# Attention: the 32-column matmul sets of a unit in three blocks instead of four

### What is the reference?

```python
q = (query @ Wq + bq).reshape(B, Nq, H, D).transpose(0, 2, 1, 3)     # B=4, Nq=1024, H=16, D=32
k = (key_value @ Wk + bk).reshape(B, Nkv, H, D).transpose(0, 2, 1, 3)  # Nkv=2048
v = (key_value @ Wv + bv).reshape(B, Nkv, H, D).transpose(0, 2, 1, 3)
attn = jnp.einsum('bhqd,bhkd->bhqk', q, k) * scale
attn = jnp.clip(attn, -CLAMP, CLAMP)
attn = jax.nn.softmax(attn, axis=-1)
x = jnp.einsum('bhqk,bhkd->bqhd', attn, v).reshape(B, Nq, Cq)
return x @ Wo + bo
...
x = x + jnp.tanh(g_xattn[0]) * _L0_xattn_ref(_layernorm(x, axis=-1), ctx_768, ...)
x = x + jnp.tanh(g_ffn[0]) * _L0_ffn_ref(_layernorm(x, axis=-1), ...)
```

### What does the change do?

The two sets that fold and add the sums become one block at the end of the step before, the first value block moves from the middle of a step to the end of an earlier one, and the transposes follow it. The steps now run: value block and transposes at the end of step 0, none in step 1, the second value block in the middle of step 2, the fold block at the end of step 3. ScalarE's copies move with them, and the ring of banks is turned to match.

```diff
-    TURN, KEYS, PV, SUMS, FOLD = 5, 6, (9, 10), 11, 12
+    TURN, KEYS, PV, FOLD = 4, 6, (8, 10), 11
...
-        return 4 + ((KVT + 1) * lane + kv + 1 + (kv >= KVT - 2)) % RING
+        return 4 + ((KVT + 1) * lane + kv + 1 + (kv >= KVT - 4)) % RING
...
-        return 4 + ((KVT + 1) * lane - 2) % RING
+        return 4 + ((KVT + 1) * lane - 4) % RING
...
-                if kv:
-                    need(pe, exp_done, KVT * unit + kv - 2 + (kv >= KVT - 2))
+                if kv == KVT - 2:
+                    if not isinstance(unit, int) or unit + 1 < UNITS:
+                        pe.wait_ge(row_copied, unit + 2)
+                else:
+                    need(pe, exp_done, KVT * unit + kv - 2 + (kv in (KVT - 4, KVT - 3)))
...
-                need(pe, exp_done, KVT * unit - 4)
+                need(pe, exp_done, KVT * unit - 6)
...
-            def fold_values(base, slot):
-
-                unit, lane, r = unit_at(base, slot, SUMS)
+            def fold(base, slot):
+
+                unit, lane, r = unit_at(base, slot, FOLD)
                 if unit is None or r:
                     return
                 pe.wait_ge(partial_done, unit + 1)
+                pe.wait_ge(gp_added, GP_ADDS * (unit + 1))
                 pe.matmul(ps[0:D, 7, :], A["fold"][:, :], partial[:, :], start=True, stop=True)
                 for g in range(1, 4):
-                    mm = pe.matmul(ps[D * g:D * (g + 1), 7, :], ones[:, :], probT[lane % 2][:, KVT - 5 + g, :],
-                                   start=True, stop=False)
-                mm.then_inc(partial_read, 1)
-
-            def last_sums(base, slot):
-                unit, lane, r = unit_at(base, slot, FOLD)
-                if unit is None or r:
-                    return
-                pe.wait_ge(gp_added, GP_ADDS * (unit + 1))
+                    pe.matmul(ps[D * g:D * (g + 1), 7, :], ones[:, :], probT[lane % 2][:, KVT - 5 + g, :],
+                              start=True, stop=False)
                 for g, tile in ((1, probT[lane % 2][:, KVT - 1, :]), (2, gp_sum[lane % 2][:, 0, :]),
...
                 keys(base, slot, 1)
-                values(base, slot, PV[0], (0, 1))
                 values(base, slot, PV[1], (2, 3))
-                fold_values(base, slot)
-                last_sums(base, slot)
-                turn_maxima(base, slot)
                 scores(base, slot, 2)
                 keys(base, slot, 2)
                 scores(base, slot, 3)
                 keys(base, slot, 3)
+                values(base, slot, PV[0], (0, 1))
+                turn_maxima(base, slot)
+                fold(base, slot)
...
-                need(act, partial_read, unit)
+                need(act, fold_done, unit)
...
                 copy_partial(base, slot)
+                exps(base, slot, 2)
+                exps(base, slot, 3)
                 copy_maxima(base, slot)
                 gather(base, slot)
-                exps(base, slot, 2)
-                exps(base, slot, 3)
```

More of the change, by code:

```diff
@@ L602, in attend @@
         partial_done = sem("partial_done")
-        partial_read = sem("partial_read")
         fold_done = sem("fold_done")
```

### What did one profiled run look like?

How to read it: one execution, slowest core, us unless ns; L and a number is a source line. 1 busy time by engine, 2 the same in 40 slices (tenths; PEclk the granted TensorE clock), 3 DMA queues, 4 the chain that set the end, 5 groups by cost and what they waited for, 6 DMA issues and landing times. The chain is left out here.

```text
span 3302.5 us, 51612 instructions
## 1 busy us (share of the span) xinstructions
PE 3096.9 (94%) x15941; PEld 1905.8 (58%) x15941; DVE 1998.2 (61%) x2788; ACT 1558.6 (47%) x2847; POOL 1911.2 (58%) x897
## 2 busy tenths in 40 slices
PE   6799979999999999999999999999564999999999
PEld 5588854444444444444444444444243788888887
DVE  8766657666766666676666667666387333333332
ACT  2222217766766777676677667677321211111111
POOL 4655538888888888888888888888453100000000
PEclk9899979999999999999999999999777999999999
DMA  4556672222221222222122222211485000000000
GB/s 165 203 193 216 213 246 63 59 58 58 58 55 47 52 58 58 58 58 53 47 54 58 58 58 58 54 46 38 147 256 166 1 26 26 26 26 26 26 13 13
DMA packets 142094, 263.25 MB, mean 80 GB/s; under 512 B 16960, under 2 KB 57920, under 8 KB 134720
## 3 DMA queue, kind: packets, MB, share of 16 engines
q1 hardware_dynamic: 141344, 253.82, 27.1%
q10 hardware_dynamic: 672, 8.39, 0.8%
HBM read 168.84 MB, written 93.32 MB: 79 GB/s over the span
## 5 line engine op out<-in xcount | busy, mean ns | idle before, releaser
L868 DVE TENSOR_REDUCE at_half_max<-ps 128x1 f32<-128x1024 f32 x1024 | 1210.0, 1221 | 555.1 <-PE ps L683 548.2
L632 POOL TENSOR_TENSOR at_gp_sum<-at_gp_sum,at_probT 128x1024 f32<-128x1024 f32 x512 | 1218.6, 2380 | 42.1
L806 ACT ACTIVATE at_probT<-ps 128x512 f32<-128x512 f32 x2048 | 1071.1, 601 | 159.8 <-PE ps L702 139.0
L683 PE MATMUL ps<-at_k_stack,at_q_stack 96*128 96x512 f32 x2048 | 877.3, 430 | 27.2 <-DMA at_k_stack<-kT_hi 17.8
L702 PE MATMUL ps<-at_q_stack,at_k_stack 98*128 98x512 f32 x2048 | 808.2, 396 | 1.4 <-ACT at_probT L806 1.1
L683 PEld LDWEIGHTS ps<-at_k_stack,at_q_stack 96*128 96x128 f32 x2048 | 389.8, 191 | 465.5 <-DVE at_half_max L868 383.2
L741 PE MATMUL ps<-at_probT,at_v_head 128*32 128x512 f32 x4096 | 492.5, 598 | 0.9 <-ACT at_probT L806 0.9
L627 POOL TENSOR_TENSOR at_gp_sum<-at_probT 128x1024 f32<-128x1024 f32 x128 | 304.2, 2377 | 316.4 <-ACT at_probT L806 316.4
L702 PEld LDWEIGHTS ps<-at_q_stack,at_k_stack 98*128 98x128 f32 x2048 | 390.2, 191 | 70.1 <-ACT at_probT L806 7.1
L1392 POOL TENSOR_TENSOR ff_x_in<-ff_x_in,ff_b_half 128x2048 f32<-128x2048 f32 x8 | 36.8, 4604 | 601.5 <-DVE ff_x_in L1414 601.5
L1377 ACT ACTIVATE ff_y<-ps,ff_b_t 128x512 f32<-128x512 f32 x128 | 88.2, 689 | 612.9 <-PE ps L1340 612.9
(11 more groups left out here) (154 smaller groups left out, 3867.9 us busy)
## 6 DMA issues: line engine op xcount, KB each, us to landing
at_k_stack<-kT_hi SPq DMA_DIRECT2D x128, 256.0 KB, 4.9
kT_hi<-kv_k_hi SPq DMA_DIRECT2D x16, 1024.0 KB, 4.2
kT_lo<-kv_k_lo SPq DMA_DIRECT2D x16, 1024.0 KB, 6.5
v_heads<-kv_v_out SPq DMA_DIRECT2D x16, 1024.0 KB, 5.7
at_q_stack<-qT_hi SPq DMA_DIRECT2D x128, 128.0 KB, 3.3
at_k_stack<-kT_lo SPq DMA_DIRECT2D x64, 256.0 KB, 4.3
at_v_head<-v_heads SPq DMA_DIRECT2D x64, 256.0 KB, 5.1
kv_c_in<-in_ctx_dram SPq DMA_DIRECT2D x16, 768.0 KB, 7.2
```

Source lines behind the costliest of these rows:

```text
L632: pool.tensor_tensor(gp_sum[lane % 2][:, :, :], gp_sum[lane % 2][:, :, :], pairs[:, 2 * i + 2:2 * i + 4, :], ALU.add).then_inc(gp_added, 1)
L683: mm = pe.matmul(ps[:, n, :], q_stack[buf][0:PARTS, rows], k_stack[buf][0:PARTS, BANK * n:BANK * (n + 1)], start=True, stop=True)
L806: act.activation(probT[lane % 2][:, kv, :], src, ACT.Exp).then_inc(exp_done, 1)
L868: dve.tensor_reduce(dst, src, AX_X, ALU.max).then_inc(max_done, 1)
```

### What were the times without the change?

| what | value |
|---|---|
| time, median of 3 | 3310.26 us (3308.72 to 3312.94) |
| profiled execution: time, span | 3304.32 us, 3302.5 us |
| TensorE busy from 1000 to 1500 us | 498.17 of 500.00 us |
| granted TensorE clock there, share of full speed | 1.00 |
| VectorE, ScalarE, GpSimd busy there | 346.52, 350.10, 410.72 us |
| GpSimd adds, one after another | 4 in 9.76 us |
| ScalarE exponentials, one after another | 4 in 2.06 us |
| starts of seven neighbouring score and key matmuls, first and last | 1319.13 us, 1320.54 us |
| starts of the first two matmuls behind a block | 1318.79 us, 1319.13 us |
| starts of three neighbouring matmuls, the second a score that waits | 1325.71, 1326.07, 1326.41 us |

### What happened to the run time?

Change in run time: +0.89%.

The changed kernel takes 3339.61 us (median of four, 3336.19 to 3342.53) against 3309.49 us before (3307.76 to 3312.94): ratio 1.0089, 95% interval 1.0072 to 1.0107. It is slower by 30 us, 0.9%. The profiled execution took 3340.62 us (span 3338.8 us). From 1000 to 1500 us the granted TensorE clock was 1.00, as before.

The account below looks back on a forecast made before the run. TensorE was taken to bound the attention loop at 14.38 us a unit; 0.80 us lost against 0.55 us saved gave +0.25 us, 32 us over 128 units, less about 1 us at the tail: 3341 us, range 3318 to 3354.

Parts of the forecast that it names:

- saved in all, with no wait for VectorE: Attention loop, per unit: joined sets, one block entry and exit fewer and a vanished score wait together save 0.55 us.
- the wait for VectorE that the kernel before had: Score waiting behind the split of the maxima: lost 0.23 us a unit, gone once the split falls under the fold block.
- two sets joined, one entry into a block and exit fewer: TensorE's blocks, per unit: joining two single sets saves 0.13 us, one entry and exit fewer saves 0.19 us.
- two single sets as one block: Fold and sums sets on TensorE: as one block they take 1.86 us, like the value block, saving 0.13 us.
- lost to two waits and restarts: Third half step of two stretches a unit: waits 0.30 us and restarts for 0.10 us, 0.80 us in all.
- net: Per unit of the attention loop: losses less savings give +0.25 us, 32 us over 128 units.
- TensorE sets the time, and what matters is when VectorE answers, not how full it is: Attention loop: TensorE takes 14.38 us a unit almost without idle time; VectorE is far from full, its answer time matters.
- VectorE would release the banks 2.29 us behind the block: Third half step: VectorE starts 1.01 us behind the block, score follows 1.28 us later; its turn comes at 1.99 us.
- A wait costs 0.10 us more to restart: TensorE behind each late score of a third half step: 0.10 us to restart on top of the 0.30 us wait.
- ScalarE and GpSimd keep up: Attention loop: ScalarE's four exponentials take about 2.1 us, GpSimd about 12.2 of 14.38 us a unit; neither holds TensorE.
- The end of the loop is about 1 us shorter: Tail after the last unit: half a step shorter, about 1 us less in all.
- The strongest other side: VectorE's reductions answer in time, only the 0.55 us saved remain, about 3240 us; faster was given 0.10.

### Why was the prediction right, but for the ends of the loop and the size of one wait?

The main cause: In each unit of the loop (one head, half its queries) TensorE works through score and key matmuls in stretches between blocks of 32-column sets (a set is four matmuls), and VectorE must have reduced a pair of score banks before TensorE may write it again. A half step is two score and two key matmuls. With three blocks a unit, two stretches are three half steps long. The third half step writes the score banks of the first, and VectorE, which needs 1.22 us for a reduction over 1024 columns and begins about 1.0 us behind the block, has not read them yet. TensorE waits twice a unit. The waits and the restarts behind them cost 0.81 us a unit, more than the 0.56 us that the change saves. This was shown by shortening the reductions alone: with maxima over 512 of the 1024 columns the changed kernel took 3238.37 us instead of 3339.61 us, and both waits were gone from its trace.

Step by step, in microseconds a unit. ScalarE copies the result of each of the 128 units once, and the column "whole loop" has means over the 127 intervals between the first and the last of these copies (the row on single sets has one block of the trace). The column "middle" has means over the 113 intervals between the 8th and the 121st copy: 14.452 before (616.94 to 2250.04), 14.678 with the change (621.98 to 2280.64), 13.855 with the change and short reductions (613.54 to 2179.11), 14.167 before with short reductions (616.77 to 2217.68). Short reductions are those over 512 of 1024 columns.

| step of the prediction | forecast | whole loop | middle | by, whole loop |
|---|---|---|---|---|
| saved in all, with no wait for VectorE | 0.55 | 0.56 | 0.60 | 14.39 before, 13.83 with the change and short reductions |
| of it: the wait for VectorE that the kernel before had | 0.23 | 0.27 | 0.28 | 14.39 before, 14.12 before with short reductions |
| of it: two sets joined, one entry into a block and exit fewer | 0.32 | 0.29 | 0.31 | 14.12 and 13.83, both with short reductions |
| two single sets as one block | 1.99 to 1.86 | 1.86 | | the fold block in the trace after |
| lost to two waits and restarts | 0.80 | 0.81 | 0.82 | 14.64 with the change, 13.83 with the change and short reductions |
| net | +0.25 | +0.25 | +0.23 | 14.39 and 14.64 |

- **TensorE sets the time, and what matters is when VectorE answers, not how full it is.** This held. VectorE was busy for 346.52 of 500 us before and 339.90 of 500 us after (both from 1000 to 1500 us): less busy, as fewer units pass in that time, and more in the way.
- **VectorE would release the banks 2.29 us behind the block, 0.30 us after TensorE's turn for the third half step at 1.99 us.** This held: the reduction starts 1.00 us behind the block and the waiting score 1.28 us after that, 2.28 us. The two parts, 1.01 and 1.28 us, were read from two different places of the old trace; both came out the same in the new place.
- **A wait costs 0.10 us more to restart.** This held, and the cost did not shrink with the wait: with reductions over 768 columns the score came only 0.035 us late and still paid 0.105 us behind it, and the kernel took 3272.9 us, not the 3238.37 us of the run with no wait.
- **The wait that goes away is worth 0.23 us a unit.** The wait was the right one, but its size came from one unit. It stood behind the split of the maxima, a group of short operations on VectorE that delayed the next reductions. In most units they start right behind the split; 19 times in the loop, in every sixth unit, VectorE starts 0.35 us later (issue in the view of the maxima, 6.6 us in all). VectorE and TensorE in such a unit of the kernel before:

```profile
1252.86 3.51 DVE L868 TENSOR_REDUCE at_half_max<-ps 128x1 f32<-128x1024 f32 x3 [0.35 <-issue]
```

```profile
1253.38 0.39 PE L702 MATMUL ps<-at_q_stack,at_k_stack 98*128 98x512 f32 x1
1254.14 0.50 PE L683 MATMUL ps<-at_k_stack,at_q_stack 96*128 96x512 f32 x1 [0.37 <-DVE at_half_max L868]
1254.47 0.40 PE L702 MATMUL ps<-at_q_stack,at_k_stack 98*128 98x512 f32 x1
```

The score again starts 1.28 us behind the reduction, but 0.76 us behind its neighbour, and 1254.47 − 1253.38 = 1.09 us against two distances of 0.235 us is a loss of 0.62 us. Five units at 0.23 us and one at 0.62 us make 0.30 us in the mean, near the 0.28 us of the table.
- **ScalarE and GpSimd keep up.** This held in the loop: with short reductions for VectorE and unchanged work for these two, TensorE ran at 13.83 us a unit.
- **The end of the loop is about 1 us shorter, as the last unit ends half a step earlier.** This step missed. From the start of the last reduction to that of the last result copy it was 2344.5 − 2319.6 = 24.9 us before and 2378.8 − 2351.9 = 26.9 us after, 2 us longer. About 1 us of that is the fold block: its first set used to run ahead of GpSimd's last addition, and now the whole block waits for it (1.8 us in the view of waits). From the end of that addition to the last result copy it was 2344.47 − 2343.30 = 1.2 us before and 2378.83 − 2376.70 = 2.1 us after. The other 1 us lies ahead of it: GpSimd's first addition of the last unit started 2330.88 − 2319.6 = 11.3 us behind the last reduction before, and 2364.29 − 2351.9 = 12.4 us after; why it started later was not followed up. The filling of the loop, which the prediction took as unchanged without saying so, grew as well: from the first score to the first result copy 516.6 − 478.38 = 38.2 us before, 519.2 − 478.19 = 41.0 us after. Its cause stays open.

That the time came within 1.4 us of the forecast is in part luck. In the middle of the loop a unit grew by 0.23 us, 29 us over 128 units and not 32 us, and the two ends added about 5 us where 1 us less had been forecast. In the profiled executions the attention stage, from the first score to the last result copy, grew by 34.5 us: 2.8 us in the filling and 31.7 us behind it, the end included. The medians differ by 30 us, with a spread of 5 to 6 us on each side, so errors of a few microseconds can't be told apart in them.

The strongest other side, that the reductions answer in time and the kernel takes about 3240 us, was sized right and not the case: 3238.37 us is what the change gives when VectorE's reductions are halved.

### What carries over to other kernels?

Work that looks like an interruption of the bottleneck engine can be the time that another engine needs to hand a buffer back. Before blocks are joined, take the longest stretch of work without a break that will be left, find in it the first reuse of a buffer, and compare the moment when the writer wants the buffer with the start plus the duration of its reader. Read waits over several units: here one unit in six waited longer than the one that was read. An engine's busy share (346.52 of 500 us, 69%, here) doesn't tell this. With two buffers (two pairs of score banks) and a reduction of 1.22 us that starts 1.00 us behind the block, a stretch here holds two half steps without a wait. For a third the reduction had to be shorter than 0.96 us, at which the score was still 0.035 us late; at 0.69 us there was no wait.

### What did the runs show of the hardware?

A score matmul that came only 0.035 us late still cost a restart of 0.10 us: the matmul behind it followed after 0.34 us instead of 0.235 us. The timeline of TensorE's weight loads in the changed kernel shows what goes with such a wait (start, us):

```profile
1317.13 0.19 PEld L682 LDWEIGHTS ps<-at_k_stack,at_q_stack 96*128 96x128 f32 x1
1317.37 0.19 PEld L704 LDWEIGHTS ps<-at_q_stack,at_k_stack 98*128 98x128 f32 x1
1318.13 0.19 PEld L682 LDWEIGHTS ps<-at_k_stack,at_q_stack 96*128 96x128 f32 x1 [0.57 <-DVE at_half_max L863]
1318.24 0.19 PEld L704 LDWEIGHTS ps<-at_q_stack,at_k_stack 98*128 98x128 f32 x1
```

In the flow a load starts some 0.23 us ahead of its own matmul, beside the matmul before it (1317.37 for the matmul at 1317.60). The load of the score that waits begins at 1318.13, when VectorE has released it, 0.01 us ahead of its own matmul at 1318.14: the head start is gone. The load behind it comes at 1318.24 and its matmul at 1318.47, 0.33 us after the score. With reductions over 768 columns, where the score was 0.035 us late, its load and its matmul both start at 1314.47, the next load at 1314.58 and its matmul at 1314.81: the same 0.34 us. The Trainium skill, page "TensorE: Matmul & The Clock Gate", section "Step-by-step: what each phase is for", says that TensorE can pull weight loads ahead of matmuls in flight, so that the next weights load while a matmul runs; the trace agrees where no wait stands before them, by these 0.23 us. That the wait holds the load back is what the row shows. That the lost head start is what costs the 0.10 us fits these rows, and no run tested it by itself.

TensorE's busy time hides most of these losses. In the changed kernel the two waits and restarts cost 0.81 of 14.64 us, 5.5%, and TensorE was busy for 489.79 us from 1000 to 1500 us, 2% short of all of it. The same window before, and before with reductions over 512 columns:

```profile
1000.00:1500.00 500.00, 498.17 (x2836) 242.69 (x2829) 346.52 (x453) 350.10 (x659) 410.72 (x174) 1.00 0.23 54
```

```profile
1000.00:1500.00 500.00, 500.00 (x2900) 250.38 (x2899) 214.36 (x457) 352.77 (x671) 420.50 (x177) 1.00 0.24 57
```

The columns are window, length, then busy time and count of TensorE's matmuls, its weight loads, VectorE, ScalarE and GpSimd, then the granted clock, the share of the DMA engines and what they moved in GB/s. Matmul time was 99.6% of the window before, and yet 1% of the kernel's time, and 1.9% of a unit's (14.39 to 14.12 us), went when only VectorE's work was shortened; the time of the weight loads in the window rose by 3% with it. The Trainium skill, page "Trainium Kernel Development and Optimization", section "Performance Expectations", calls matmul busy time a bad metric for how close a kernel is to its roofline, because matmuls are pipelined, and names the busy share of weight loads as a good one; these two rows agree in direction. Exact prices came from the distances between starts.
